# Squares in three single-rate passes, row products on GpSimd, VectorE two chunks late: a two-layer interaction tower

**Profile.** One profiled execution on the slowest core, in us unless ns is written; L12 is line 12 of the kernel. 1 busy time (PEld: TensorE's weight loads), 2 busy tenths in 40 slices (PEclk: granted clock), 3 DMA queues, 4 the chain that ended last, 5 costly groups with the idle time before them and its releaser, 6 DMA issues.

```text
span 938.3 us, 13568 instructions
## 1 busy us (share of the span) xinstructions
PE 897.4 (96%) x3740; PEld 684.6 (73%) x3740; DVE 788.7 (84%) x2358; ACT 706.0 (75%) x2332; POOL 710.8 (76%) x422
## 2 busy tenths in 40 slices
PE   1299999999999999999999999999999999999999
PEld 0267777777777777777777777777777777777775
DVE  4058899898899998988998998889888998988891
ACT  3178787778788778787787787887877787887772
POOL 6777888888888888888888888877667676766672
PEclk9999999999999999999999999999999999999999
DMA  6000000000000000000000000000000000000000
GB/s 174 13 11 3 4 3 4 3 3 3 4 4 3 3 4 3 4 3 4 4 3 4 3 4 4 4 2 1 2 1 1 0 1 1 1 0 1 1 1 0
DMA packets 9332, 6.82 MB, mean 7 GB/s; under 512 B 4279, under 2 KB 7959, under 8 KB 9256
## 3 DMA queue, kind: packets, MB, share of 16 engines
q0 software_dynamic: 4096, 2.11, 1.5%
q1 hardware_dynamic: 4002, 3.28, 1.3%
q10 hardware_dynamic: 1158, 0.57, 0.2%
HBM read 5.95 MB, written 0.00 MB: 6 GB/s over the span
## 4 chain that ended last, share of the span: by engine, by line
PE 94%; POOL 3%; DVE 1%; issue 1%; DMA 1%; ACT 0%
PE bank L251 25%; PE bank L252 25%; PE bank L255 25%; PE bank L244 12%; PE bank L234 3%; POOL sb_emb L179 3%; PE bank L226 1%; PE bank L240 1%; PE bank L309 1%; PE bank L341 1%; DVE sb_acc L611 1%; PE bank L299 1%; PE bank L298 1%; PE bank L300 0%; DMA sb_ids<-ids 0%
## 5 line engine op out<-in xcount | busy, mean ns | idle before, releaser
L430 ACT ACTIVATE sb_prod<-bank,sb_emb 128x128 f32<-128x128 f32 x2048 | 584.6, 369 | 175.8 <-PE bank L255 173.2
L611 DVE SCALAR_TENSOR_TENSOR sb_acc<-bank,sb_emb,sb_acc 128x128 f32<-128x128 f32 x1792 | 502.4, 339 | 73.6 <-PE bank L255 73.6
L251 PE MATMUL bank<-sb_w_hi,sb_c_hi 128*128 128x512 f32 x1024 | 452.9, 442 | 1.3 <-DVE sb_acc L611 0.9
L190 POOL TENSOR_TENSOR sb_gpair<-sb_prod 128x1024 f32<-128x1024 f32 x128 | 312.7, 2443 | 167.7 <-ACT sb_prod L430 165.8
L255 PE MATMUL bank<-sb_w_hi,sb_c_lo 128*128 128x512 f32 x1024 | 401.5, 392 | 0.0
L252 PE MATMUL bank<-sb_w_lo,sb_c_hi 128*128 128x512 f32 x1024 | 401.1, 392 | 0.0
L251 PEld LDWEIGHTS bank<-sb_w_hi,sb_c_hi 128*128 128x128 f32 x1024 | 192.6, 188 | 68.5 <-DVE sb_acc L608 13.7
L252 PEld LDWEIGHTS bank<-sb_w_lo,sb_c_hi 128*128 128x128 f32 x1024 | 192.7, 188 | 66.8 <-issue 29.8
L255 PEld LDWEIGHTS bank<-sb_w_hi,sb_c_lo 128*128 128x128 f32 x1024 | 192.1, 188 | 42.7 <-DVE sb_c_lo L544 0.4
L193 POOL TENSOR_TENSOR sb_gsum<-sb_gpair 128x512 f32<-128x512 f32 x128 | 192.8, 1506 | 10.0
L179 POOL DMA_INDIRECT sb_emb<-tbl,sb_ids x128 | 127.6, 997 | 28.4 <-issue 17.2
(11 more groups left out here) (68 smaller groups left out, 304.4 us busy)
## 6 DMA issues: line engine op xcount, KB each, us to landing
sb_emb<-tbl,sb_ids POOLq DMA_INDIRECT x128, 2.4
sb_wt<-W_top SPq DMA_DIRECT2D x2, 512.0 KB
sb_w0m<-w_a ACTq DMA_DIRECT2D x1, 256.0 KB
sb_w0m_b<-w_b ACTq DMA_DIRECT2D x1, 256.0 KB
sb_ids<-ids SPq DMA_DIRECT2D x1, 64.0 KB, 3.1
sb_wt_d<-W_top SPq DMA_DIRECT2D x1, 32.0 KB
sb_dense<-dense_ctx SPq DMA_DIRECT2D x1, 32.0 KB
sb_w0t<-w_a ACTq DMA_DIRECT2D x1, 24.0 KB
```

What stands on the lines that cost most here:

```text
L190: nc.gpsimd.tensor_tensor(out=gpair[:, :], in0=both[:, 0:2 * BANK], in1=both[:, 2 * BANK:4 * BANK], op=ALU.add).then_inc(sums, 1)
L251: nc.tensor.matmul(bank[:, :], hi, w1_hi[:, cols], start=True, stop=False)
L430: last_product = nc.scalar.activation(prod[:, k % PROD_RING, cols], bank[:, cols], ACT.Copy, scale=emb[:, t, h, d0 + c:d0 + c + 1])
L611: ins = nc.vector.scalar_tensor_tensor(out=half, in0=source, scalar=x_h, in1=half, op0=ALU.mult, op1=ALU.add)
```

**Timings so far.**

| | us |
|---|---|
| median of 3 runs | 940.34 (940.28 to 940.38) |
| the profiled execution's own time | 940.1 |
| its span in the profile | 938.3 |
| TensorE matmul busy | 897.4 (96%) |
| VectorE busy | 788.7 (84%) |
| GpSimd busy | 710.8 (76%) |
| ScalarE busy | 706.0 (75%) |
| one Square of 128x512, mean (128 of them) | 0.614 |
| share of the chain that ended last: PE / POOL / DVE | 94% / 3% / 1% |

**Reference program.**

```python
def _cin_forward(inputs, filters):            # inputs: (512, 32 fields, 32 dims)
    x0 = inputs; prev = inputs; outs = []
    for W in filters:                         # (1, 32*32, 128), (1, 32*128, 128)
        z = jnp.einsum('bhd,bmd->bhmd', x0, prev)
        ...
        cur = jnp.einsum('bpd,pn->bnd', z, W[0])
        cur = jax.nn.relu(cur)
        prev = cur
        outs.append(cur)
    return jnp.sum(jnp.concatenate(outs, axis=1), axis=-1)
...
h = jnp.concatenate([z, dense_ctx], axis=1)
h = jnp.maximum(h @ W_top1 + b_top1, 0.0)
h = jnp.maximum(h @ W_top2 + b_top2, 0.0)
y = h @ W_top3
```

**Modification.** The fp32 matmul on the squares becomes three single-rate passes: ScalarE squares into PSUM and copies the high part out, VectorE subtracts to get the low part, and the filter is split the same way once at the start. From group 2 on, the staging operations that VectorE made (product of the tail, the two low parts) are made by GpSimd. GpSimd folds each chunk's sum to 256 columns in a ring of four; VectorE works on a chunk's odd banks two chunks after ScalarE's even banks of that chunk, and its first two multiply-adds of each half start from that fold. The add of the fold by group is gone, and the last two chunks of VectorE run after the loop.

```diff
+STT_CHUNK = STEPS_CHUNK * H_BANK
+CHUNKS = D_GROUP * GROUPS
+BEHIND = 2
+SUM_STEPS, FOLD_RING = 3, 4
-X_HIGH_AT, T_HIGH_AT, HIGH_AT = 1, 4, 13
-TAIL_MADE_AT, X_LOW_AT, T_LOW_AT, LOW_AT, S1_AT = 1, 2, 5, 13, 15
-FINISH_AT = {7: 0, 8: 1, 10: 2}
+X_HIGH_AT, T_HIGH_AT, HIGH_AT = 0, 4, 13
+LOW_AT, S1_AT = 13, 15
+FINISH_AT = {8: 0, 10: 1}
+Z_LO_RING = 2
...
 # GpSimd
-            def add_products(g, c):
...
+            def add_products(chunk):
+                pool.wait_ge(products, STEPS_CHUNK * (chunk + 1))
...
-                nc.gpsimd.tensor_tensor(out=gsum[:, c, :], in0=gpair[:, 0:BANK], in1=gpair[:, BANK:2 * BANK],
+                nc.gpsimd.tensor_tensor(out=gsum[:, :], in0=gpair[:, 0:BANK], in1=gpair[:, BANK:2 * BANK],
...
-            def fold(g):
...
+                if chunk >= FOLD_RING:
+                    pool.wait_ge(stt_done, STT_CHUNK * (chunk - FOLD_RING) + 2)
+                nc.gpsimd.tensor_tensor(out=gfold[:, chunk % FOLD_RING, :], in0=gsum[:, 0:BANK // 2],
+                                        in1=gsum[:, BANK // 2:BANK], op=ALU.add).then_inc(sums, 1)
...
-                    add_products(g, c)
-                fold(g)
+                    if c == 0 and g + 2 < GROUPS:
+                        make_tail(g + 2)
+                        x_low_part(g + 2)
+                    if c == 1 and g + 2 < GROUPS:
+                        tail_low_part(g + 2)
+                    add_products(D_GROUP * g + c)
 # TensorE
             def pairs_layer1(n, kq):
-                pe.wait_ge(squared, KQ * n + kq + 1)
-                nc.tensor.matmul(ps_c1[:, :], w0q[:, kq, :], squares[:, kq, :], start=False,
-                                 stop=kq == KQ - 1).then_inc(l1_steps, 1)
+                low = z_lo[:, (KQ * n + kq) % Z_LO_RING, :]
+                pe.wait_ge(squared, 2 * (KQ * n + kq + 1))
+                nc.tensor.matmul(ps_c1[:, :], w0q_hi[:, kq, :], z_hi[:, kq, :], start=False, stop=False)
+                nc.tensor.matmul(ps_c1[:, :], w0q_lo[:, kq, :], z_hi[:, kq, :], start=False, stop=False)
+                pe.wait_ge(low_squared, KQ * n + kq + 1)
+                nc.tensor.matmul(ps_c1[:, :], w0q_hi[:, kq, :], low, start=False, stop=kq == KQ - 1).then_inc(l1_steps, 1)
...
-                    products_bank(g, s, hq + 1, ps_dve[k % DVE_RING], dve_full)
+                    if chunk >= BEHIND:
+                        dve_bank(chunk - BEHIND, i)
...
+            for chunk in range(CHUNKS - BEHIND, CHUNKS):
+                for i in range(STEPS_CHUNK):
+                    dve_bank(chunk, i)
 # ScalarE
             def square(n, kq):
                 act.wait_ge(summed, k + 1)
+                nc.scalar.activation(bank[:, :], bank[:, :], ACT.Square).then_inc(squared, 1)
+                act.wait_ge(squared, 2 * k + 1)
                 if n >= 1:
                     act.wait_ge(l1_steps, KQ * (n - 1) + kq + 1)
-                nc.scalar.activation(squares[:, kq, :], bank[:, :], ACT.Square).then_inc(squared, 1)
+                nc.scalar.activation(z_hi[:, kq, :], bank[:, :], ACT.Copy).then_inc(squared, 1)
 # VectorE
+            def low_square(n, kq):
+                k, bank = KQ * n + kq, sums_bank(n, kq)
+                dve.wait_ge(squared, 2 * (k + 1))
+                if k >= Z_LO_RING:
+                    dve.wait_ge(l1_steps, k + 1 - Z_LO_RING)
+                nc.vector.tensor_tensor(out=z_lo[:, k % Z_LO_RING, :], in0=bank[:, :], in1=z_hi[:, kq, :].bitcast(f32),
+                                        op=ALU.subtract).then_inc(low_squared, 1)
...
-                    nc.vector.tensor_tensor(out=acc[:, parity, :, :], in0=acc[:, parity, :, :], in1=gfold[:, :, :],
-                                            op=ALU.add).then_inc(final_steps, 1)
...
+            def chunk_bank(chunk, i):
...
+                if i == 0:
+                    dve.wait_ge(sums, SUM_STEPS * (chunk + 1))
...
+                dve.wait_ge(dve_full, k + 1)
...
+                    if i == 0 and j < 2:
+                        before = gfold[:, chunk % FOLD_RING, half]
+                    else:
+                        before = so_far
...
+                    nc.vector.scalar_tensor_tensor(out=so_far, in0=bank[:, j * MAPS:(j + 1) * MAPS], scalar=emb[:, t, h, d:d + 1],
+                                                   in1=before, op0=ALU.mult, op1=ALU.add).then_inc(stt_done, 1)
...
+                    if chunk >= BEHIND:
+                        chunk_bank(chunk - BEHIND, s % STEPS_CHUNK)
                     if g + 1 < GROUPS:
+                        if s in SUMS_AT:
+                            low_square(g + 1, SUMS_AT[s])
```

More of the change, by code:

```diff
@@ L31 @@
 ACT_RING, DVE_RING, PROD_RING = 3, 3, 2 * STEPS_CHUNK
-STT_N = STEPS * H_BANK
-SUM_N = 2 * D_GROUP
+STT_CHUNK = STEPS_CHUNK * H_BANK
+CHUNKS = D_GROUP * GROUPS
+BEHIND = 2
+SUM_STEPS, FOLD_RING = 3, 4
 SUMS_AT = {0: 0, 3: 1, 6: 2, 9: 3}
@@ L82, in cin_tower @@
         xt = sb("xt", [P, 2, D_GROUP * P], f32r)
-        squares = sb("squares", [P, KQ, D_GROUP * P])
+        z_hi = sb("z_hi", [P, KQ, D_GROUP * P], f32r)
+        z_lo = sb("z_lo", [P, Z_LO_RING, D_GROUP * P], f32r)
         w0m = sb("w0m", [P, KQ, MAPS])
@@ L87, in cin_tower @@
         w0q = w0m_b
+        w0q_hi = sb("w0q_hi", [P, KQ, MAPS], f32r)
+        w0q_lo = sb("w0q_lo", [P, KQ, MAPS], f32r)
         w0t = sb("w0t", [P, MAPS])
@@ L104, in cin_tower @@
         gpair = sb("gpair", [P, 2 * BANK])
-        gsum = sb("gsum", [P, D_GROUP, BANK])
-        gfold = sb("gfold", [P, D_GROUP, BANK // 2])
+        gsum = sb("gsum", [P, BANK])
+        gfold = sb("gfold", [P, FOLD_RING, BANK // 2])
         acc = sb("acc", [P, 2, D_GROUP, 2 * MAPS])
@@ L137, in cin_tower @@
         w1_hi_ready, lo_staged, w1_lo_ready = map(sem, ("w1_hi_ready", "lo_staged", "w1_lo_ready"))
-        x_high, tail_made, tail_high, staged = map(sem, ("x_high", "tail_made", "tail_high", "staged"))
-        turned, evacuated, summed, squared, l1_steps = map(sem, ("turned", "evacuated", "summed", "squared", "l1_steps"))
+        x_high, tail_made, tail_high = map(sem, ("x_high", "tail_made", "tail_high"))
+        tail_first, staged_first, staged = map(sem, ("tail_first", "staged_first", "staged"))
+        turned, evacuated, summed, squared, low_squared, l1_steps = map(sem, ("turned", "evacuated", "summed", "squared", "low_squared", "l1_steps"))
+        w0_split = sem("w0_split")
         hi_ready, lo_ready, c1_free = map(sem, ("hi_ready", "lo_ready", "c1_free"))
         act_full, dve_full, products, stt_done = map(sem, ("act_full", "dve_full", "products", "stt_done"))
-        sums, folded, final_steps = map(sem, ("sums", "folded", "final_steps"))
+        sums, final_steps = map(sem, ("sums", "final_steps"))
         mlp_fold, mlp_turned, mlp_copied = map(sem, ("mlp_fold", "mlp_turned", "mlp_copied"))
@@ L181, in gather @@
                     in_offset=bass.IndirectOffsetOnAxis(ap=ids_sb[:, t, f:f + 1], axis=0)).then_inc(landed, 16)
-            def add_products(g, c):
[L184 to L189, removed]
+            def add_products(chunk):
+                pool.wait_ge(products, STEPS_CHUNK * (chunk + 1))
+                first = chunk % 2 * STEPS_CHUNK
+                both = prod[:, first:first + STEPS_CHUNK, :].rearrange("p k n -> p (k n)")
@@ L190, in add_products @@
                 nc.gpsimd.tensor_tensor(out=gpair[:, :], in0=both[:, 0:2 * BANK], in1=both[:, 2 * BANK:4 * BANK],
                                         op=ALU.add).then_inc(sums, 1)
-                pool.wait_ge(sums, SUM_N * g + 2 * c + 1)
-                nc.gpsimd.tensor_tensor(out=gsum[:, c, :], in0=gpair[:, 0:BANK], in1=gpair[:, BANK:2 * BANK],
+                pool.wait_ge(sums, SUM_STEPS * chunk + 1)
+                nc.gpsimd.tensor_tensor(out=gsum[:, :], in0=gpair[:, 0:BANK], in1=gpair[:, BANK:2 * BANK],
@@ L194, in add_products @@
                                         op=ALU.add).then_inc(sums, 1)
-            def fold(g):
[L197 to L201, removed]
+                pool.wait_ge(sums, SUM_STEPS * chunk + 2)
+                if chunk >= FOLD_RING:
+                    pool.wait_ge(stt_done, STT_CHUNK * (chunk - FOLD_RING) + 2)
@@ new lines, in add_products, with x_rows, make_tail @@
+                nc.gpsimd.tensor_tensor(out=gfold[:, chunk % FOLD_RING, :], in0=gsum[:, 0:BANK // 2],
+                                        in1=gsum[:, BANK // 2:BANK], op=ALU.add).then_inc(sums, 1)
+            def x_rows(n):
+                t, d0 = n // GROUPS_TILE, D_GROUP * (n % GROUPS_TILE)
+                return emb[:, t, :, d0:d0 + D_GROUP].rearrange("p f d -> p d f")
+            def make_tail(n):
+                if n % GROUPS_TILE == 0:
+                    pool.wait_ge(gathered[n // GROUPS_TILE], 16 * FIELDS)
+                if n >= 4:
+                    pool.wait_ge(staged, 2 * (n - 3))
+                else:
+                    pool.wait_ge(staged_first, 2 * (n - 1))
+                rows = x_rows(n)
```

(120 more changed lines are left out.)

**Forecast.** The prediction took TensorE to bound the kernel and summed 940.3 - 21 (matmuls) + 8 (drain) + 4 (first group) + 2 (GpSimd waiting) = 933 us, range 923 to 951 us.

**Outcome.** Change in run time: -1.6%.

The changed kernel took 925.5 us (median of four, 924.36 to 926.55) against 940.31 us before; the ratio is 0.9843, 95% interval 0.9826 to 0.986. The profiled execution took 926.38 us with a span of 924.6 us, 13.7 us less than the 938.3 us of before.

The account below looks back on a forecast made before the run.

Parts of the forecast that it names:

- The direction and the bound: Whole kernel: faster, chance 0.64 (0.08 within 0.2%, 0.28 slower), with TensorE busy throughout and setting the pace.
- The matmul saving: TensorE, squares: three passes at 0.69 us replace 0.86 us, removing 0.17 us four times in 31 groups, 21 us.
- GpSimd as the tight engine: GpSimd in the 21 gathering groups of 32: 1.5 to 3.9 us more, 23.9 to 26.3 us without gaps.
- 2 us of waiting: GpSimd while it gathers: a little waiting expected, 2 us in all.
- the way to a slower kernel: GpSimd's group takes 27.5 us and sets the pace of 21 groups; kernel near 955 us; chance of slower 0.28.
- VectorE loses more than it gains: VectorE in the loop, busy 24.8 us of 26.97 us before: the change removes more work than it adds.
- The ends: Start and end of the kernel: two costs, about 4 us in the first group and 8 us after the loop.
- The first group's longer way: First group: squares pass through a copy and a subtraction before TensorE can go on, about 4 us.
- The drain of VectorE's last two chunks: After the loop: 32 multiply-adds at 0.28 us are 9 us, of which 8 us counted.
- The first two chunks: Start of the loop: TensorE has less to do, but little is given back, as ScalarE has all its work there.

**Why the kernel got faster, and where the prediction went wrong.**

The main cause: TensorE sets the pace of the loop (busy 297.7 of 300 us read there after the change), and replacing the four fp32 matmuls of a group by three single-rate passes each cut the group from 26.98 us to 26.12 us. With the fp32 matmul put back into the changed kernel (and, with it, the copy and the subtraction that only the passes need taken out), the group took 26.98 us again and the kernel 941.8 us instead of 925.5 us. The other parts of the change save nothing by themselves; they let VectorE keep up. The three passes alone made the kernel slower, 1008.2 us. With the staging of the rows (three small row operations) moved to GpSimd as well it took 948.9 us, and with the delay and the folds by chunk 925.5 us.

The prediction was 933 us, 7.3 us less than before, where 14.8 us were measured. The direction and the bound were right; the terms:

- **The matmul saving was mis-sized.** Read at one spot of TensorE's timeline, an fp32 matmul cost 0.86 us and three passes 0.69 us, 0.17 us four times in 31 groups: 21 us. By the period it is 0.855/4 = 0.214 us each, 26.5 us in all. In the mean of six groups after, the three passes take 0.69 us, as read. In the mean of eight groups before, the fp32 matmul took about 0.90 us. Together with the pass behind it, it takes 1.09 us, as read; but the reading took off 0.24 us for that pass (which gives 0.85 us, not 0.86 us) where the same pass takes 0.226 us in the changed kernel, and the eight passes that follow take 1.84 us where they take 1.81 us in the changed kernel. What makes these eight longer is not shown. This is the largest missed term, 5.5 us, and the step that put the forecast at half of the measured gain. The Trainium skill ("FP8 and Floating Point Precision", section "TensorE Precision Notes") counts four passes for true FP32; the saving of 0.214 us agrees with it, about one pass of 0.23 us.
- **GpSimd as the tight engine: wrong.** The prediction had it at up to 26.3 us a group without gaps, counted 2 us of waiting, and saw the way to a slower kernel there. It measured 0.88 x 26.12 = 22.9 us. (The prediction's own ranges add up to 1.3 to 4.0 us more a group, not 1.5 to 3.9 us.) Its folds of 256 columns took 0.74 us and the three row operations 0.54, 0.43 and 0.33 us, inside the ranges given. Its other adds became shorter (1.37 us instead of 1.51 us for 512 columns), and no wait of TensorE in the loop was for GpSimd itself.
- **"VectorE loses more than it gains": right in the sum (24.8 us a group before, 23.2 us after), for a reason the prediction did not have.** It took VectorE's long operations for VectorE's own work. Most of their time was waiting: the low part of the rows, a subtraction of 128 columns, took 1.54 us before, 2.38 us with the passes alone, and 0.39 us once GpSimd's adds were cut to 8 columns. Moved to GpSimd it takes 0.54 us. With the adds cut, the passes alone ran in 917.3 us. So the danger to this change was VectorE, held up by GpSimd. It still shows in the three groups in which VectorE folds a finished tile: a 128-column add waits 2 us behind GpSimd, TensorE waits for VectorE, and about 1.7 us are lost each time, 5.1 us that the prediction did not have. With VectorE's folds spread over the steps of their group, the profiled span was 3.2 us shorter; with GpSimd's adds cut short, no group was longer than the others.
- **The ends.** The first group's longer way was put at 4 us and 3.8 us came out, in part by luck. From TensorE's last first-layer matmul ahead of the squares to ScalarE's first write of `c1_hi`, the first layer's output, it was 3.91 us before and 7.29 us after; with passes and row operations moved but VectorE in step, the same way took 5.96 us at full clock. So the copy and the subtraction cost about 2.0 us, a lower granted clock in that stretch about 1.3 us, and 0.4 us had been lost ahead of it. The drain of VectorE's last two chunks was put at 8 us; the end grew by 5.95 us, and by 6.2 us in the changed kernel with the fp32 matmul put back; why it is less than 8 us is open. The first two chunks, said to give little back, gave 2.1 us (the interval between the first two writes of `c1_hi` is 2.9 us shorter, of which 0.86 us are the matmuls).

Together: -26.5 + 5.1 + 3.8 + 5.95 - 2.1 = about -13.7 us, the difference of the profiled spans. The median run is 0.9 us better than the profiled one.

Was the delay needed? With passes and row operations moved, but VectorE in step and its add of the group's fold left out, the kernel took 919.2 us in groups of 26.13 us. With that add left in it took 948.9 us. So the removed add (3.1 us, of which 1.2 us is work) is what counted. The delay is how the change gets rid of it, and the changed kernel takes about 6 us more than the kernel that simply leaves the add out.

**What to carry to other kernels.**

Before counting on an engine's slack, compare an operation's length with its length where the neighbour is idle: the same subtraction of 128 columns took 0.39 us and 2.38 us here. An operation of VectorE with two SBUF operands that is moved to GpSimd, or turned into the start value of a sum that reads PSUM, freed more here than its own work. And check the price of an instruction on the bottleneck engine against the period of the whole loop: two neighbouring starts missed a fifth of the saving here.

**What the runs showed of the hardware.**

- VectorE's operations on two SBUF operands wait for GpSimd's running add. Those of 64 and 128 columns that meet one end 0.12 to 0.17 us behind it (2.41 us for 128 columns in the changed kernel). It goes both ways. With the passes alone, GpSimd's add of 512 columns took 1.56 us in the mean, and 1.37 us in the changed kernel, which has fewer such operations; beside VectorE's add of 1,024 columns it took 2.16 us. The rows of VectorE, then of GpSimd, in the kernel with the passes alone:

```profile
308.92 1.83 DVE L587 TENSOR_TENSOR sb_acc<-sb_acc,sb_gfold 128x1024 f32<-128x1024 f32 x1
```

```profile
307.26 2.40 POOL L195 TENSOR_TENSOR sb_gpair<-sb_prod 128x1024 f32<-128x1024 f32 x1 [3.67 <-ACT sb_prod L441]
309.74 2.16 POOL L198 TENSOR_TENSOR sb_gsum<-sb_gpair 128x512 f32<-128x512 f32 x1
```

VectorE's subtraction with one operand in PSUM stayed at 0.68 to 0.69 us in every kernel that has it. The Trainium skill ("SBUF — State Buffer", section "Who interferes with whom") states the rule: a VectorE instruction with two SBUF inputs "contends with a GpSimd instruction that reads SBUF", and of the pair of ports that the two engines share it says "it's an exclusive lock". These traces agree with it.

- TensorE's granted clock fell for a moment in the first group. In the profiled run of the changed kernel it was 0.57 of full speed from 53 to 56 us, mostly the lower level of 1.2 GHz, after a wait of 1.83 us for the first low part, and a pass took 0.43 us instead of 0.23 us. With passes and row operations moved and VectorE in step, TensorE waited the same 1.83 us there and the granted clock in that stretch stayed at 1.00, so the wait by itself does not settle it. The four runs are two pairs: mean clock 0.998 with 926.4 and 926.6 us, 1.000 with 924.4 and 924.6 us. In the kernel with the passes alone, where TensorE waited in nearly every group, up to 2.0 us at a time, the granted clock was 0.96 from 200 to 500 us.
